# Cross attention with token-by-channel outputs, a column of ones for the sums, and turned exponentials copied by two engines

**Trace summary.** How to read it: one execution, slowest core, us unless ns; L and a number is a source line. 1 busy time by engine, 2 the same in 40 slices (tenths; PEclk the granted TensorE clock), 3 DMA queues, 4 the chain that set the end, 5 groups by cost and what they waited for, 6 DMA issues and landing times. The chain is left out here.

```text
span 1311.6 us, 22230 instructions
## 1 busy us (share of the span) xinstructions
PE 1019.3 (78%) x7903; PEld 640.5 (49%) x7903; DVE 770.9 (59%) x2308; ACT 525.8 (40%) x1482; POOL 459.1 (35%) x577
## 2 busy tenths in 40 slices
PE   4886898789787878963887897789887688961994
PEld 2553565367444423351553565457644433341894
DVE  6877963784444593165886873695344594262343
ACT  1752663465211104710762574376211103720773
POOL 6115621760321102435313831461130101425584
PEclk9998998999878697975998898999988687975998
DMA  5000100300001000016000100210000000013223
GB/s 203 2 2 17 34 10 0 97 22 6 19 0 64 1 1 1 1 71 215 9 10 12 36 13 1 81 34 10 0 19 34 31 1 0 2 67 101 58 67 115
DMA packets 26704, 48.18 MB, mean 37 GB/s; under 512 B 6605, under 2 KB 18001, under 8 KB 25184
## 3 DMA queue, kind: packets, MB, share of 16 engines
q1 hardware_dynamic: 24064, 42.48, 10.3%
q0 software_dynamic: 2528, 4.24, 1.0%
HBM read 31.72 MB, written 8.51 MB: 31 GB/s over the span
## 5 line engine op out<-in xcount | busy, mean ns | idle before, releaser
L671 PE MATMUL ps<-place,hT 128*128 128x512 f32 x224 | 127.2, 676 | 31.5 <-DVE normal L1382 29.4
L1663 POOL TENSOR_SCALAR small<-mv 128x4 f32<-128x4 f32 x32 | 7.3, 229 | 310.8 <-DVE mv L1261 310.8
L1714 POOL TENSOR_TENSOR rn<-rn,mhalf 128x8 f32<-128x8 f32 x64 | 112.7, 1761 | 5.3
L1069 ACT ACTIVATE probs<-probs,nm 128x77 f32<-128x77 f32 x256 | 88.3, 346 | 58.2 <-DVE nm L1353 58.0
L1546 DVE TENSOR_REDUCE region<-ps 128x2 f32<-128x768 f32 (+3 forms) x88 | 91.8, 1121 | 12.5 <-PE ps L948 12.5
L662 PE MATMUL ps<-cs,probs 128*77 128x128 f32 (+1 forms) x512 | 77.0, 281 | 20.2 <-ACT probs L1097 8.4
L662 PEld LDWEIGHTS ps<-cs,probs 128*77 128x77 f32 (+1 forms) x512 | 60.7, 147 | 50.3 <-issue 20.3
L1216 ACT ACTIVATE probs<-ps 128x1024 f32<-128x1024 f32 (+3 forms) x44 | 28.4, 707 | 141.9 <-PE ps L971 141.9
L1558 DVE COPY region<-ps 64x512 f32<-64x512 f32 x32 | 22.0, 689 | 97.8 <-PE ps L984 97.3
L971 PE MATMUL ps<-region 32*128 32x128 f32 (+3 forms) x512 | 75.0, 520 | 2.9 <-DVE region L1548 2.8
L1778 POOL TENSOR_SCALAR_AFFINE_SELECT probs<-probs 128x256 f32<-128x256 f32 x44 | 17.6, 407 | 164.9 <-ACT probs L1216 163.9
(11 more groups left out here) (268 smaller groups left out, 2474.0 us busy)
## 6 DMA issues: line engine op xcount, KB each, us to landing
region<-region SPq DMA_DIRECT2D x56, 130.0 KB, 2.3
place<-weights SPq DMA_DIRECT2D x4, 1668.0 KB, 10.9
region<-down_in SPq DMA_DIRECT2D x2, 2064.0 KB, 8.7
place<-constants SPq DMA_DIRECT2D x2, 2048.0 KB, 8.0
place<-up_in SPq DMA_DIRECT2D x2, 2048.0 KB, 7.9
region<-rows SPq DMA_DIRECT2D x39, 65.0 KB, 1.9
region<-routed SPq DMA_DIRECT2D x8, 256.0 KB, 4.7
wt<-weights SPq DMA_DIRECT2D x2, 640.0 KB, 6.0
```

Of the source, the lines that this page charges most:

```text
L671: last = nc.tensor.matmul(bank[0:rows, 0:cols], lhsT, rhs, start=(i == 0), stop=(i == len(terms) - 1))
L1069: last = nc.scalar.activation(row, row, ACT.Exp, bias=st.nm[:, i % 2, n:n + 1], accum_out=st.sums_of[:, t % 2, 4 * g + n:4 * g + n + 1])
L1714: g.tensor_tensor(rn, rn, mhalf[:, 0:8], ALU.pow).then_inc(st.norms.sem, 1)
```

**Starting point.**

| | us |
|---|---|
| median of 3 runs | 1310.9 (1308.78 to 1311.49) |
| the profiled execution's own time | 1313.42 |
| its span | 1311.6 |
| PE busy in the span | 1019.3 (78%) |
| DVE busy | 770.9 (59%) |
| ACT busy | 525.8 (40%) |
| POOL busy | 459.1 (35%) |
| L1069, ACT exponentials of stage A, x256 | 88.3, 346 ns each |
| L1340, DVE copies of turned exponentials, x64 | 43.3, 677 ns each |
| L662, PE turns of the exponentials (both attentions with this helper), x512 | 77.0, 281 ns each |

**Task.**

```python
# x: (4, 512, 128), ctx: (4, 77, 128), mask: (4, 1, 512, 77); H = 16, Dk = 8
n = layernorm(x)
Q = (n @ Wq + bq).reshape(4, 512, 16, 8)
K = (ctx @ Wk + bk).reshape(4, 77, 16, 8)
V = (ctx @ Wv + bv).reshape(4, 77, 16, 8)
s = einsum('bqhd,bkhd->bhqk', Q, K) / sqrt(8) + mask * -1e15
p = exp(s - s.max(-1))                     # softmax over 77 keys
o = einsum('bhqk,bkhd->bqhd', p / p.sum(-1), V).reshape(4, 512, 128)
x = x + o @ Wo + bo
# then: two local attention layers with a gated feed-forward, an
# autocorrelation attention, a causal attention and a routed
# feed-forward with 8 experts
```

**Change tried.** The output product now takes the turned exponentials as weights and the values as the moving operand, so that a tile's outputs are token by channel. Each head's values have a ninth column of ones, whose product is the sum of the exponentials. VectorE inverts a tile's 16 sums from that bank and multiplies the outputs; TensorE turns the result (128 by 128), ScalarE copies it out, and the projection is one product instead of four. The exponentials no longer collect sums. Odd units of turned exponentials are copied out by ScalarE, ahead of its exponentials of that step, even ones by VectorE. The projection's weights are no longer padded.

```diff
 WEIGHTS = (
-    [("aq", P), ("ak", P), ("av", P), ("ao", 4 * P), ("abq", 1), ("abk", 1), ("abv", P), ("abo", P)]
+    [("aq", P), ("ak", P), ("av", P), ("ao", P), ("abq", 1), ("abk", 1), ("abv", P), ("abo", P)]
...
-        self.vA = part(1408, HEADS, 32)
+        self.vA = part(1408, HEADS, HD + 1)
...
-        self.recip, self.rwide = turned_qk[:, 0, :], turned_qk[:, 1, :]
-        self.oP = self.hT[:].rearrange("p (j q) -> p j q", j=4)
+        self.oA = turned_qk[:, 1, 0:P]
+        self.oAT = self.hT[:, 0:P]
...
-                    def spread_reciprocals(st, stage, t):
-                        pe.wait_ge(*st.widened.done((stage, t)))
-                        reuse(st.T)
-                        key = (stage + " r", t)
-                        bank = st.T.take(key)
-                        for j in range(4):
-                            last = nc.tensor.matmul(bank[:, j * P:(j + 1) * P],
-                                                    st.rwide[:, j * P:(j + 1) * P], ident, start=True, stop=True)
-                        last.then_inc(st.T.fill(key), 1)
...
                         yield "A q"
                         pe.wait_ge(*M.emptied("A q"))
                         pe.wait_ge(*st.prepared.done("A kv"))
-                        wo = w("ao").rearrange("p (j d) -> p j d", j=4)
-                        for i in range(NA + 5):
-                            if i >= USE and (i - USE) % 4 == 3:
-                                spread_reciprocals(st, "A", (i - USE) // 4)
+                        for i in range(NA + 6):
                             if i < NA:
                                 t, g = divmod(i, 4)
                                 product(st, ("A s", i), [(tile(st.QT, t), st.kTmA[:, 4 * g:4 * g + 4, :].rearrange("p h k -> p (h k)"))],
                                     bank = M.take(("A o", t))
                                 pe.wait_ge(*T.emptied(("A p", u)))
                                 for n in range(4):
-                                    last = nc.tensor.matmul(bank[32 * n:32 * n + 32, g * P:(g + 1) * P], st.vA[:, 4 * g + n, :],
-                                                            st.probsT[:, u % 2, n * P:(n + 1) * P], start=True, stop=True)
+                                    at = (4 * g + n) * (HD + 1)
+                                    last = nc.tensor.matmul(bank[:, at:at + HD + 1], st.probsT[0:CTX, u % 2, n * P:(n + 1) * P],
+                                                            st.vA[0:CTX, 4 * g + n, :], start=True, stop=True)
                                 if g == 3:
                                     last.then_inc(M.fill(("A o", t)), 1)
-                            if 4 + USE <= i < NA + 4 and i % 4 == USE % 4:
+                            if i >= 4 + USE and (i - USE) % 4 == 0:
                                 t = (i - 4 - USE) // 4
                                 pe.wait_ge(*M.emptied(("A o", t)))
-                                product(st, ("A wo", t), [(st.oP[:, j, :], wo[:, j, :]) for j in range(4)], cols=P, ring=T)
+                                turn(st, ("A oT", t), lambda n: st.oA, n=1)
+                            if i >= 5 + USE and (i - USE) % 4 == 1:
+                                t = (i - 5 - USE) // 4
+                                pe.wait_ge(*T.emptied(("A oT", t)))
+                                product(st, ("A wo", t), [(st.oAT, w("ao"))], cols=P, ring=T)
                             yield ("A", i)
...
                         yield "A q"
-                        for i in range(NA + 5):
+                        for i in range(NA + 6):
+                            if i >= 5 + USE and (i - USE) % 4 == 1:
+                                key = ("A oT", (i - 5 - USE) // 4)
+                                nc.scalar.activation(st.oAT, turned(key)[:, 0:P], ACT.Copy).then_inc(T.empty(key), 1)
+                            if TURN <= i < NA + TURN and (i - TURN) % 2:
+                                turned_out(("A p", i - TURN), i - TURN, rows=CTX)
                             if i < NA:
-                                t, g = divmod(i, 4)
                                 act.wait_ge(*st.maxima.done(("A", i)))
                                 for n in range(4):
                                     row = st.probs[:, i % 2, n * CTX:(n + 1) * CTX]
-                                    last = nc.scalar.activation(row, row, ACT.Exp, bias=st.nm[:, i % 2, n:n + 1],
-                                                                accum_out=st.sums_of[:, t % 2, 4 * g + n:4 * g + n + 1])
+                                    last = nc.scalar.activation(row, row, ACT.Exp, bias=st.nm[:, i % 2, n:n + 1])
                                 last.then_inc(st.exps.sem, 1)
                             yield ("A", i)
...
-                        def reciprocals(stage, t, u):
-                            dve.wait_ge(*st.exps.done((stage, u)))
+                        def normalize(t):
+                            key = ("A o", t)
                             if t:
-                                dve.wait_ge(*st.widened.done((stage, t - 1)))
-                            v.reciprocal(st.rsum[:], st.sums_of[:, t % 2, :]).then_inc(st.reciprocals.sem, 1)
-                        def spread_out(stage, t):
-                            if t:
-                                dve.wait_ge(*M.emptied((stage + " o", t - 1)))
-                            v.tensor_copy(st.recip, made((stage + " r", t), T)).then_inc(T.empty((stage + " r", t)), 1)
-                        def normalize(stage, t):
-                            dve.wait_ge(*T.emptied((stage + " r", t)))
-                            dve.wait_ge(*M.filled((stage + " o", t)))
-                            if t:
-                                dve.wait_ge(*T.filled((stage + " wo", t - 1)))
-                            v.tensor_tensor(st.oP.rearrange("p j q -> p (j q)"), M.bank((stage + " o", t)), st.recip, ALU.mult
-                                            ).then_inc(M.empty((stage + " o", t)), 1)
+                                dve.wait_ge(*T.filled(("A oT", t - 1)))
+                            src = made(key)[:, 0:HEADS * (HD + 1)].rearrange("p (h d) -> p h d", h=HEADS)
+                            link(v.reciprocal(st.rsum[:], src[:, :, HD]))
+                            v.tensor_tensor(st.oA.rearrange("p (h d) -> p h d", h=HEADS), src[:, :, 0:HD],
+                                            st.rsum[:, :, None].broadcast_to([P, HEADS, HD]), ALU.mult).then_inc(M.empty(key), 1)
...
                         yield "A n"
                         kv = made("A kv")
-                        v.memset(st.vA[:], 0.0)
+                        v.memset(st.vA[0:CTX, :, HD:HD + 1], 1.0)
...
-                        for i in range(NA + 5):
-                            if i >= 5 + USE and (i - USE) % 4 == 1:
-                                t = (i - 5 - USE) // 4
+                        for i in range(NA + 6):
+                            if i >= 6 + USE and (i - USE) % 4 == 2:
+                                t = (i - 6 - USE) // 4
                                 if t == 0:
                                     dve.wait_ge(*st.biased.done("A"))
                                 add_tile(("A wo", t), x, t)
                                 if t + 1 < TILES:
                                     dve.wait_ge(*T.emptied(("A wo", t)))
                                     v.bn_stats(st.stats[:, t], x[:, t])
-                            if i >= 4 + USE and i % 4 == USE % 4:
-                                normalize("A", (i - 4 - USE) // 4)
-                            if i >= USE and (i - USE) % 4 == 3:
-                                spread_out("A", (i - USE) // 4)
-                            if TURN <= i < NA + TURN:
+                            if i >= 4 + USE and (i - USE) % 4 == 0:
+                                normalize((i - 4 - USE) // 4)
+                            if TURN <= i < NA + TURN and (i - TURN) % 2 == 0:
                                 u, key = i - TURN, ("A p", i - TURN)
                                 v.tensor_copy(st.probsT[0:CTX, u % 2, :], made(key, T)[0:CTX, :]).then_inc(T.empty(key), 1)
...
                                 v.tensor_scalar(nm[:, k, :], mx[:, k, :], -1.0, None, ALU.mult).then_inc(st.maxima.sem, 1)
-                            if 4 <= i <= NA and i % 4 == 0:
-                                reciprocals("A", (i - 1) // 4, i - 1)
                             yield ("A", i)
...
-                        def widen(stage, t):
-                            pool.wait_ge(*st.reciprocals.done((stage, t)))
-                            if t:
-                                pool.wait_ge(*T.filled((stage + " r", t - 1)))
-                            g.tensor_copy(st.rwide.rearrange("p (h r) -> p h r", h=HEADS),
-                                          st.rsum[:, :, None].broadcast_to([P, HEADS, 32])).then_inc(st.widened.sem, 1)
                         def add_bias(stream, name):
```

(13 more changed lines are left out.)

**After the run.** New time over old: 1.0363, so slower.

| | before | after |
|---|---|---|
| median, us | 1309.98 (4 runs) | 1357.49 (1352.66 to 1362.56, 4 runs) |
| ratio, 95% interval | | 1.0363 (1.0322 to 1.0403) |
| the profiled execution's own time, us | 1313.42 | 1362.56 |
| its span, us | 1311.6 | 1360.5 |
| mean granted clock, share of 2.4 GHz | 0.886 | 0.833 |

A forecast was written before the change was run, and what follows sets the result against it. TensorE and its exchanges with VectorE over the single turned bank bound the loop: 70 us of TensorE plus 3 us of bubbles, 73 us a round against 74. With smaller savings, 3 us less in all: 1308 us, range 1296 to 1322.

The forecast's parts named there:

- The bound: First cross attention, each round: TensorE and its exchanges with VectorE over the single turned bank set the pace.
- What is removed: Same attention: reciprocal spread and its VectorE copy, three quarters of the output projection, half of VectorE's 0.68 us copies.
- reciprocal spread: Same attention: dropping it saves about 1.16 us of TensorE per tile and stream, and its VectorE copy.
- three quarters of the output projection: Same attention: dropping these takes the projection from 1.1 us to about 0.3.
- The price of the output products: Every half-step: eight products with 128-column weights make about 0.92 us against 0.36, plus 0.55 us.
- plain half-step: One step of one stream in this attention: 1.51 us of TensorE before the change, summed at 2.07 us after it.
- The failed step: TensorE's sum for a round of this attention: 32 half-steps of 2.07 us plus 8 times 0.45 us is 70 us.
- The other side: Attention loop bound by TensorE, narrow products lower the granted clock: 5 us more per round, 1321 us; slower in all 0.37.
- The other rival: Same loop: ScalarE's ordered copies stall the turns on every tile; 5 us more per round, 1321 us; slower in all 0.37.
- The forecast at the full clock: Whole kernel: 3 us less in all, 1308 us; faster 0.47, within 0.2% 0.16, slower 0.37.

**Why the prediction was wrong.**

**Main cause.** The loop's clock. The prediction summed TensorE's work in the changed attention at the 2.4 GHz that the kernel before showed there. With the new output products, of 9 moving columns each, the granted clock fell to 1.2 GHz about 30 us into each attention and stayed there, a half-step (one step of one stream, 32 in each attention) took 3.59 us instead of 1.85, and each of the two attentions became 24 to 25 us longer. That is the whole loss: 1357.49 us against 1309.98, and 1360.5 against 1311.6 in the two traces. With the same products moving 128 columns instead of 9, the clock in the stretch from 54 to 98 us was 0.96 instead of 0.54, and the kernel took 1306.2 us. With the products left narrow and a discarded 308-column product added to each unit, the clock in that stretch was 1.00 and the kernel took 1328.5 us.

- **The bound.** The prediction said that TensorE and its exchanges over the single turned bank set the pace, and summed the changed loop as TensorE's time plus waits. That it would be bound by TensorE was named only as a danger. It was: in the kernel after, TensorE was busy 42.77 of the 44 us from 54 to 98 us, VectorE 17.12.
- **What is removed.** The prediction counted on the dropped reciprocal spread, three quarters of the output projection and VectorE's copies. VectorE's share went: its busy time fell from 770.9 to 739.1 us. A tile's new turn and single projection product took 0.14 and 0.30 us from start to start, 0.44 in all where 0.45 was forecast. At half the clock VectorE only waited more.
- **The price of the output products.** It put eight weight loads of 128 columns at 0.92 us against 0.36, from a row with 16 moving columns. Measured at the full clock: 0.81 us. The term was 0.11 us too high. The turn, taken as 0.53, was 0.44, and the scores, taken as 0.62, were 0.60, so a plain half-step took 1.85 us where 2.07 was forecast.
- **The failed step.** "The sum for TensorE in a round: 32 half-steps of 2.07 us plus 8 times 0.45 us is 70 us" took the clock as given. What failed is its first term: 2.07 us stands for a half-step at the full clock, and behind the fall, in about 20 of 32 half-steps, it took 3.59. The products by which the new ones had been priced held a sign of this: their stretch, with 16 moving columns each, started at a clock of 1.00 and went on, from 377.8 to 380.1 us, at 0.69, while TensorE was busy all the time. The two stretches, in the kernel before:

```profile
375.60:377.80 2.20, 2.06 (x19) 1.96 (x18) 1.74 (x7) 0.00 (x0) 0.00 (x0) 1.00 0.01 4
377.80:380.10 2.30, 2.30 (x16) 2.28 (x15) 0.00 (x0) 0.00 (x0) 0.00 (x0) 0.69 0.00 0
```

- **The other side.** A fall of the clock through narrow products was named as the strongest way to a slower kernel, but priced at 5 us a round above the kernel before, for 1321 us. About 20 of the 32 half-steps ran at half the clock. By estimate they cost (3.59 less 1.85) times 20, or 35 us, less what the loop would have lost anyway in waits; 24 to 25 us a round were measured. A clock of two levels, in a loop that TensorE bounds, should have been priced at its lower level for most of the loop. The range ended 35 us too low because of this.
- **The other rival.** ScalarE's ordered copies were the second way named. With VectorE making all copies the changed kernel took 1360.22 us, no better. But the same half of the copies put alone into the kernel before made it slower, 1326.05 us against 1310.87, where 0.36 us of outputs stand behind a turn to cover ScalarE's 0.6 us copy, and TensorE waited 6.5 us a round for these copies. In the changed kernel 0.81 us or more stand there, and TensorE waited 0.3 us for them in all; with 128 moving columns, at the full clock, TensorE never waited for them.
- **The forecast at the full clock.** The forecast of 1308 us is near the 1306.2 us of the run with wide moving columns. In part that is luck. That run's half-step was 1.85 us, not 2.07, which makes 7 us less over 32, while the waits were put at 3 us a round, and TensorE stood idle 8.2 of the 74 us from 24 to 98 us (busy 65.80); 5.3 us of that went on waits for ScalarE's copy of a tile's turned outputs. This nearness does not make the forecast for the narrow products right.

The Trainium skill, page "TensorE: Matmul & The Clock Gate", section "What's actually happening", says that the default state of this clock is throttled and that activity releases the throttle, with 1.2 and 2.4 GHz as the levels. The trace agrees on the levels, 0.50 and 1.00, and each part of a half-step nearly doubles between them (scores 0.60 to 1.17 us, turn 0.44 to 0.85, outputs 0.81 to 1.57). The same page's section "HAM oscillation — how this bites in real kernels" sums the rule up as having no long idle gaps of TensorE. Here that was not enough: in the second round TensorE was recorded as busy 19.38 of the 20 us from 650 to 670 us, with no wait over 0.24 us, and the clock fell. The measurement decides.

What stays open is how the clock comes to fall. In two runs moving columns were added, in the output products or beside them, and the clock was 1.00 from 54 to 90 us; no run separates the columns from other measures of work. That the narrow loop ran at the full clock for its first 30 us in both rounds, and what ended that, was not settled either. In round one a pause of 1.15 us lay just before the fall, in round two only waits of up to 0.24 us; the run with 128 moving columns had the same pause of 1.15 us at the same place and kept its clock of 1.00.

**What to carry to other kernels.**

Before an operand swap that makes the moving side narrow, ask what else TensorE streams in that period, and price the loop at 1.2 GHz as well: here, with weight loads of 128 columns and 9 moving columns between them, the clock fell and a half-step went from 1.85 to 3.59 us. If the clock row of the page has dropped where TensorE is recorded as busy, try wider moving operands, whose extra columns later products overwrite: fourteen times the columns cost 0.09 us per eight products and brought back 51 us. And before a copy moves to an engine that also has ordered work, ask what covers it: put alone into the kernel before, ScalarE's half of the copies cost 15 us.

**What the runs showed of the hardware.**

- A product of 128 weight columns costs about the same with 9 as with 128 moving columns at the full clock: 0.81 against 0.90 us per eight, and 1.85 us for the whole half-step with either. The Trainium skill, page "TensorE: Matmul & The Clock Gate", section "LDWEIGHTS (loading the stationary operand)", has the time of a load go by its columns, P / 1.2 ns, and not by the contraction rows; for 128 columns that makes 107 ns, an estimate by its formula. The 0.10 us per load and product here, with 77 rows, agrees at the full clock; at half of it eight took 1.57 us, 0.20 us each, and there the measurement decides.
- The half clock stayed in a loop in which TensorE hardly rested: the clock was 0.50 from 60 to 126 us, where TensorE was recorded as busy 65.40 of 66 us, and again in round two from 670 us to the end of the loop.
- Needless work can pay: one discarded product in each unit took 0.52 us, the clock stayed at 1.00 where it had been 0.50, and the half-step was 2.37 us instead of 3.59.
- The same two pauses of TensorE, 0.8 and 1.15 us, stood at the same place in two kernels. The clock fell to 0.50 behind them with 9 moving columns per output product, and stayed at 1.00 with 128.
